# Denser dummy matmuls, sampling in order of need, and attention and experts rebuilt on values plus one

**Profile.** One profiled execution on the slowest core, in us unless ns is written; L12 is line 12 of the kernel. 1 busy time (PEld: TensorE's weight loads), 2 busy tenths in 40 slices (PEclk: granted clock), 3 DMA queues, 4 the chain that ended last, 5 costly groups with the idle time before them and its releaser, 6 DMA issues.

```text
span 106.9 us, 1448 instructions
## 1 busy us (share of the span) xinstructions
PE 78.2 (73%) x533; PEld 65.0 (61%) x533; DVE 67.1 (63%) x127; ACT 30.8 (29%) x66; POOL 44.1 (41%) x73
## 2 busy tenths in 40 slices
PE   3797999489801995599399965979448899957820
PEld 3696499389602994599399954956124588933400
DVE  2046200427968999907828934882997268989990
ACT  0441000696991410100740002154934130101100
POOL 6019999700526999999300000000003300494440
PEclk9999999999985599859999999999975555695555
DMA  0214300028400000000000000000000000000022
GB/s 26 83 32 92 62 8 0 6 65 257 123 0 3 0 0 0 0 0 6 3 0 0 0 0 3 6 0 0 0 0 0 0 6 0 0 0 0 3 46 53
DMA packets 5115, 2.36 MB, mean 22 GB/s; under 512 B 4290, under 2 KB 4643, under 8 KB 5107
## 3 DMA queue, kind: packets, MB, share of 16 engines
q1 hardware_dynamic: 4675, 2.06, 8.1%
q10 hardware_dynamic: 432, 0.20, 0.7%
HBM read 0.81 MB, written 0.26 MB: 10 GB/s over the span
## 4 chain that ended last, share of the span: by engine, by line
PE 40%; DVE 35%; ACT 11%; issue 6%; DMA 3%; DVEq 1%; POOL 1%; POOLq 0%
DVE image_all L936 8%; PE ps L580 7%; PE ps L492 7%; PE ps L532 5%; DVE prod L288 4%; DVE att_d L1084 4%; DMA x_rows<-in_x 3%; ACT absoff L777 2%; DVE image_all L1132 2%; PE ps L592 2%; ACT hat L781 2%; PE ps L692 2%; PE ps L522 2%; PE ps L654 2%; DVE prod L1167 2%
## 5 line engine op out<-in xcount | busy, mean ns | idle before, releaser
L580 PE MATMUL ps<-wide_ident,prod 128*128 128x128 f32 x81 | 13.0, 334 | 9.5 <-DVE prod L288 9.5
L580 PEld LDWEIGHTS ps<-wide_ident,prod 128*128 128x128 f32 x81 | 12.2, 178 | 10.3 <-DVE prod L288 5.6
L936 DVE TENSOR_TENSOR image_all<-ps,images 128x1024 f32<-128x1024 f32 (+3 forms) x8 | 14.2, 1818 | 6.4 <-PE ps L580 6.4
L492 PE MATMUL ps<-wide_ident 128*128 128x128 f32 x70 | 14.4, 367 | 1.8 <-POOL wide_ident L367 1.8
L492 PEld LDWEIGHTS ps<-wide_ident 128*128 128x128 f32 x70 | 12.8, 270 | 4.0 <-issue 2.2
L476 POOL TENSOR_TENSOR prod<-prod,tok 128x256 f32<-128x256 f32 x2 | 1.9, 964 | 30.3 <-DVE prod L1091 30.3
L592 PE MATMUL ps<-wide_ident,image_all 128*128 128x128 f32 x100 | 12.0, 274 | 0.0
L592 PEld LDWEIGHTS ps<-wide_ident,image_all 128*128 128x128 f32 x100 | 11.0, 141 | 0.2 <-DVE image_all L936 0.2
L483 POOL TENSOR_TENSOR image_all<-image_all 128x512 f32<-128x512 f32 (+1 forms) x6 | 6.0, 1008 | 11.1 <-DVE image_all L1132 10.9
L284 POOL TENSOR_TENSOR my<-prob,hat 128x384 f32<-128x384 f32 x8 | 7.8, 1000 | 2.3 <-DVE ps L284 2.3
L288 DVE TENSOR_TENSOR prod<-ps,hat 128x1152 f32<-128x1152 f32 x6 | 7.9, 1351 | 0.4 <-ACT ps L797 0.3
(11 more groups left out here) (171 smaller groups left out, 131.4 us busy)
## 6 DMA issues: line engine op xcount, KB each, us to landing
images<-images SPq DMA_DIRECT2D x2, 300.0 KB, 4.1
images<-images SPq DMA_DIRECT2D x2, 280.0 KB, 3.5
x_tok<-in_x SPq DMA_DIRECT2D x4, 64.0 KB, 2.3
out_dram<-prod SPq DMA_DIRECT2D x3, 64.0 KB, 2.2
x_rows<-in_x SPq DMA_DIRECT2D x1, 128.0 KB, 2.7
x_rows<-in_x ACTq DMA_DIRECT2D x1, 128.0 KB, 3.1
expert<-in_expert_w SPq DMA_DIRECT2D x4, 32.0 KB
out_dram<-prod ACTq DMA_DIRECT2D x1, 64.0 KB, 2.5
```

The costliest lines, as they stand in the source:

```text
L492: pe.matmul(pbank(bank, P), ident, ident, start=True, stop=True)
L580: ins = pe.matmul(coef_rows(ty, tx, tx + 1), prod[:, ky, dy, kx * D + dx, :], ident, start=first[tx // 4], stop=((ky, dy) == PAIRS_OF_ROW[ ...
L936: v.tensor_tensor(taps[:, ty % SLOTS, t0:t1, :, :], bcast(coef_rows(ty, t0, t1).rearrange("p (t j) -> p t j", j=P), 2, GC), images[:, t0:t ...
```

**Timings so far.**

| | us |
|---|---|
| median of 3 runs | 107.4 |
| lowest and highest run | 107.09, 108.33 |
| the profiled execution | 108.61 |
| its span, first to last instruction | 106.9 |
| mean granted clock of TensorE in it | 0.837 |

**Task.**

```
g = group_norm(x)                                   # each channel of an image on its own
x_proj = g @ w_in + b_in
x1 = gelu(layer_norm(depthwise_conv3x3(g)))
offset, mask = x1 @ w_off + b_off, softmax over 9 taps(x1 @ w_msk + b_msk)
conv = (sum over 9 taps of mask * bilinear_sample(x_proj, tap + offset)) @ w_out + b_out
x = x + conv                                        # per pixel and per group of 4 channels
t = layer_norm(x as 256 tokens per image)
a = softmax(t @ t.T) @ t
t2 = x + a
r = layer_norm(t2)
gates = top-2 of softmax(r @ router_w + router_b) over 8 experts, scaled to sum 1
out = t2 + sum over experts of gate * (r @ expert_w + expert_b)
```

**Change tried.** Up to the sampling: the dummies at the start go from 3, 3, 2 to 5, 5, 4. 26 new ones follow the projection ("hats"). The turn of `vec_rows` moves ahead of the second dummies, the turn of the layer norm's vectors and its copy behind the convolution. In the sampling weights and products change places so that each is made when the next tap row needs it. `flag` is made before `products(3)`, the image's turn and its copy come later.

In attention: GpSimd makes `tok_q` = normalised tokens plus one, which `weighted` takes as values. As the normalised tokens of a row sum to zero over the 32 channels, the sum over channels of the attended values is 32 times the row's sum of exponentials, so `attended` gets the divisor from what it reads anyway, and `row_sums` goes. The one is taken off again (in `tok_c`, and for the residual in `tok` by GpSimd). The order on VectorE now finishes group 0's norm first. `scores` runs image by image.

In the experts: the router and the experts work on the centred tokens, not the normalised ones; the deviation goes into `logit` and into the gates (`gate_s`). `choose` runs once for both groups, the router's bias is added by VectorE. The sum over experts is done by TensorE (`sum_experts`, eight accumulating matmuls with the identity for each part) in the bank that holds the residual and the chosen bias, ScalarE copies the result out (`keep_result`). GpSimd's pair sums, VectorE's last reduction and `finish` go. The dummies in attention and experts go, 18 new ones ("choice") stand ahead of the turn of the gates.

```diff
-PAIRS_OF_ROW = tuple(tuple((ky, ty - ky) for ky in range(K) if 0 <= ty - ky < D) for ty in range(TW))
+PAIRS_OF_ROW = (((0, 0),), ((0, 1), (1, 0)), ((0, 2), (2, 0), (1, 1)), ((2, 1), (1, 2)), ((2, 2),))
-WARM = {"start": 3, "group sums": 3, "squares": 2, "normalised": 1, "layer norm": 0,
-        "projection weights": 1, "token norm": 12, "lnT": 2, "second norm": 3,
-        "second norm, last group": 6, "ln2T": 2}
+WARM = {"start": 5, "group sums": 5, "squares": 4, "normalised": 1, "hats": 26, "layer norm": 0,
+        "projection weights": 1, "token norm": 11, "choice": 18}
+        LOGITS = (1, 0)
+        EXPERT = (7, 5, 6, 1, 0, 7, 5, 6)
 # gpsimd
+                g.wait_ge(tok_normed, ga + 1)
+                g.tensor_scalar(tok_q[:, t, :], tok_ln[:, t, :], 1.0, None, ALU.add).then_inc(values_ready, 1)
+                g.tensor_scalar(tok[:, t, :], tok[:, t, :], -1.0, None, ALU.add).then_inc(values_ready, 1)
-            for pair in range(GA * GI // 2 - 1):
...
+            g.tensor_tensor(gate[:, :, :], second[:, :, :], bcast(top[:, 4, :], 2, NE), ALU.mult).then_inc(gate_ready, 1)
 # tensor, sampling
+            keep_warm(SPARE, WARM["hats"])
             add_weights(0)
             add_weights(1)
             add_taps(0)
             add_weights(2)
+            (the sum for flag)
             add_taps(1)
             add_weights(3)
+            add_weights(4)
             add_taps(2)
+            (wait for flag, image's four turns)
-            add_weights(4)
             add_taps(3)
             add_taps(4)
 # tensor, attention to the end
             for ga in range(GA):
                 pe.wait_ge(tok_normed, ga + 1)
                 channels_first(2 - ga, tok_ln, ga).then_inc(lnT_done, 1)
+                scores(ga)
+            weighted(0)
+            att_to_tokens(0)
+            weighted(1)
+            pe.wait_ge(tok2_centred, 1)
+            channels_first(2, tok_c, 0).then_inc(ln2T_done, 1)
+            att_to_tokens(1)
             pe.wait_ge(late_ready, 4)
             router(0)
+            pe.wait_ge(tok2_centred, 2)
+            channels_first(2, tok_c, 1).then_inc(ln2T_done, 1)
             router(1)
+            for n in range(3):
+                experts(n)
             residual(0)
             residual(1)
+            experts(3)
+            experts(4)
+            keep_warm(2, WARM["choice"])
+            turn_gates()
+            experts(5)
+            chosen_bias(0)
+            chosen_bias(1)
+            experts(6)
+            experts(7)
+            sum_experts(0, 0, 2)
+            sum_experts(0, 2, 4)
+            sum_experts(1, 0, 2)
+            sum_experts(1, 2, 3)
+            sum_experts(1, 3, 4)
+            def sum_experts(ga, q0, q1):
+                pe.wait_ge(gated_ready, ga * GI + q1)
+                total = pbank(PV + ga, GT * C).rearrange("p (h q c) -> p h q c", h=HALVES, q=GI)[:, :, q0:q1, :]
+                for e in range(NE):
+                    ins = pe.matmul(total, ident, gated[:, ga, q0:q1, :, e, :].rearrange("p q h c -> p h q c"),
+                                    start=False, stop=(e == NE - 1 and q1 == GI), skip_group_check=True)
+            def experts(n):
+                if n >= 5:
+                    pe.wait_ge(gated_ready, n - 4)
+                elif n >= 3:
+                    pe.wait_ge(logits_kept, n - 2)
...
 # vector, sampling
             products(0)
-            products(1)
             weights(3)
             weights(4)
+            products(1)
+            weights(5)
             products(2)
-            weights(5)
+            (flag)
             products(3)
-            products(4)
             (reciprocal rden)
-            (flag)
+            products(4)
 # vector, attention and experts
+                then(v.tensor_reduce(att_d[:, g], o, AX, ALU.add))
+                then(v.reciprocal(att_r[:, g], att_d[:, g]))
+                v.scalar_tensor_tensor(out=att[:, g, :], in0=o, scalar=float(C), in1=bcast(att_r[:, g], 2, C),
+                                       op0=ALU.mult, op1=ALU.mult).then_inc(att_ready, 1)
...
+            logits(0)
+            sum_squares(1, tok2_squared).then_inc(tok2_summed, 1)
+            logits(1)
+            choose()
             gated_experts(0)
-            choose(1)
             gated_experts(1)
```

More of the change, by code:

```diff
@@ L500, in _ @@
             ins.then_inc(xT_done, 1)
-            keep_warm(7, WARM["group sums"])
             pe.wait_ge(vec_in, 2 * 16)
@@ L504, in _ @@
                          ident[0:NP + 1, 0:NP + 1]).then_inc(vec_T, 1)
+            keep_warm(7, WARM["group sums"])
             def over_segments(at, even, odd):
@@ L601, in _ @@
             add_weights(2)
+            pe.wait_ge(over_ready, 1)
+            pe.matmul(ps[0:1, SPARE, 0:1], over_all[:, :], ones[:, 0:1], start=True, stop=True).then_inc(flag_sum, 1)
             add_taps(1)
+            add_weights(3)
+            add_weights(4)
+            add_taps(2)
+            pe.wait_ge(flag_ready, 1)
             for c in range(GC):
@@ L687, in experts @@
[L687 to L694 removed]
+                pe.wait_ge(att_ready, ga + 1)
@@ new lines, in residual, with turn_gates, chosen_bias @@
+                pe.matmul(pbank(PV + ga, GT * C), ident, tok2[:, ga * GT:(ga + 1) * GT, :], start=True, stop=False,
+                          skip_group_check=True)
+            def turn_gates():
+                pe.wait_ge(gate_ready, 1)
+                for ga in range(GA):
+                    ins = pe.transpose(ps[0:GT * NE, 2, (2 + ga) * P:(3 + ga) * P], gate[:, ga * GT:(ga + 1) * GT, :], ident)
+                ins.then_inc(gateT_done, 1)
+            def chosen_bias(ga):
+                pe.wait_ge(gateT_ready, 1)
+                pe.matmul(pbank(PV + ga, GT * C), gateT[:, ga, :], expert_b_bd[:, :, :], start=False, stop=False,
+                          skip_group_check=True)
@@ L1061, in by_deviation, with tokens @@
                 scale(ga, dst, normed)
-            v.wait_ge(x_tok_ready, 1)
-            for ga in range(GA):
+            def tokens(ga):
                 v.wait_ge(conv_out, ga + 1)
@@ new lines, in logits, with choose @@
+                v.tensor_tensor(logit[:, g, :], pbank(LOGITS[ga], GT * NE).rearrange("p (t e) -> p t e", e=NE),
+                                bcast(tok_r[:, g], 2, NE), ALU.mult).then_inc(logits_kept, 1)
+                v.wait_ge(logits_kept, ga + 1)
+                then(v.tensor_tensor(logit[:, g, :], logit[:, g, :], bcast(router_b_all[:, :], 1, GT), ALU.add))
+            def choose():
+                best, gap, e, total, rtotal, mark, scaled = (top[:, i, :] for i in range(7))
+                marks = lsame[:, :, :]
+                then(v.tensor_reduce(best, logit[:, :, :], AX, ALU.max))
+                then(v.tensor_tensor(l_rest[:, :, :], logit[:, :, :], bcast(best, 2, NE), ALU.subtract))
+                then(v.scalar_tensor_tensor(out=marks, in0=l_rest[:, :, :], scalar=0.0, in1=bcast(priority[:, :], 1, NT),
@@ new lines, in choose @@
+                then(v.tensor_tensor(second[:, :, :], marks, bcast(mark, 2, NE), ALU.is_equal))
+                v.wait_ge(rtotal_ready, 1)
+                v.tensor_tensor(scaled, rtotal, tok_r[:, :], ALU.mult)
+                then(v.tensor_tensor(second[:, :, :], second[:, :, :], bcast(e, 2, NE), ALU.mult))
+                v.tensor_tensor(second[:, :, :], first[:, :, :], second[:, :, :], ALU.add).then_inc(chosen, 1)
+                v.wait_ge(chosen, 1)
+                then(v.tensor_tensor(gate_s[:, :, :], second[:, :, :], bcast(scaled, 2, NE), ALU.mult))
```

266 lines of the change are left out of this document (104 added, 162 removed).

**Outcome.** New time over old: 0.945, so faster.

The changed kernel takes 101.65 us (median of 4 runs, 101.27 to 102.25), the kernel before, in the same comparison, 107.87 (107.09 to 110.94): a ratio of 0.945, 95% interval 0.935 to 0.955. The forecast was 99.1 with a range of 94.0 to 104.5. The profiled execution took 101.27 us, its span is 99.5 against 106.9. The kernel before scatters by 3.8 us from run to run; the ratios leave disturbed executions out.

The account below looks back on a forecast made before the run. No engine was taken as the bound, but who waits for whom and TensorE's clock level. Span 106.9 - 4.2 (start) - 5.9 (sampling) + 1.8 (end) = 98.6; + 1.7 - 1.2 = 99.1 us, range 94.0 to 104.5.

Parts of the forecast that it names:

- The start: Start up to the convolution: more dummies and moved turns raise TensorE's clock, convolution ends at 14.6, not 18.8: -4.2 us.
- The hats: The 26 dummies after the projection: nothing on the path, as the first product stands behind the third weights until 37.0.
- The order of need: Sampling: reordered weights and products remove VectorE's waits for TensorE; `samp` comes at 58.2, not 64.09: -5.9 us.
- rival (c): Sampling: the new order gains only a third, because TensorE passes its waits on: 103 us; chance 0.09.
- The bound of -6.5: Sampling: the most the new order could gain, -6.5 us, if TensorE ends with product 4.
- Rival (e): Sampling: transposes don't hold the clock, about 185 at 0.21 us bring `samp` near 74: 115 us; chance 0.02.
- Tokens and choice: Attention and expert choice: scores 0.95 us earlier, choice 4.8 us, gated experts end at 93.5 instead of 101.4.
- The end: Experts' end: sums on TensorE behind 18 dummies, clock falling near 83; kernel at 108.7 against 106.9: +1.8 us.
- Rival (a): Attention and choice: the clock does not fall before the choice, 3.6 us less, 95.5 us; chance 0.25.
- Rival (b): Start: the clock stays low despite the added dummies, +4.8, 103.9 us; chance 0.13.
- Rival (d): Experts' end: the clock stays at half through the sums, slower than before at 111 us; chance 0.06.
- the last step of the sum: From span to time: 98.6 plus 1.7 outside the span, less 1.2 for the median, gives 99.1 us.

Follow-up runs that it names:

- experiment 2: Changed kernel with the start's dummies back at 3, 3, 2 and both turns at their old places: 106.27 us, ratio 0.981.
- experiment 4: Changed kernel without the 26 dummies at the hats: 102.22 us, ratio 0.948.
- experiment 3: Changed kernel with the old order of weights, products, flag and image turn in the sampling: 109.2 us, ratio 0.996.
- experiment 6: Changed kernel with ten dummies in the attention's gaps on TensorE and 9 instead of 18 in the choice: 96.93 us, ratio 0.897.
- experiment 7: Changed kernel with the 18 dummies of the choice on 32 rows of the identity instead of 128: 109.02 us, ratio 1.002.
- second set: The changes in attention and experts; alone, with everything up to the sampling as in the kernel before: 113.19 us, ratio 1.048.
- first set: The changes up to the sampling; alone on the kernel before, with old attention and experts: 97.22 us, ratio 0.898.
- experiment 1: Two kernels, each with one half of the change: up to the sampling only, 97.22 us; attention and experts only, 113.19 us.
- experiment 8: Changed kernel with the last two partial expert sums, 64 columns each, as one on 128 columns: 100.62 us.

**Why the prediction was right, and where its terms were off.**

- *The start, -4.2.* It was -4.6, mostly by the mechanism given (experiment 2). `x_devsq` fell less than forecast, to 0.35.
- *The hats, 0.* Confirmed (experiment 4).
- *The order of need, -5.9.* -6.5 in the profile, about 5.5 by undoing it (experiment 3). The forecast's rival (c) falls. TensorE ended 1.5 us behind product 4, as laid out. The bound of -6.5 "if TensorE ends with product 4" was wrongly worked out: by the forecast's own layout (product 4 to 56.4) it would be -7.5, as the 1.8 us of branch is idle time too. The measured value came out at -6.5 with TensorE late.
- *Rival (e), that transposes keep the clock at half* (the sentence of the Trainium skill, "TensorE: Matmul & The Clock Gate", Part 4). The trace of the changed kernel without the hats' dummies disagrees too: there the clock rose at 32.9, in transposes of weights, and held through 20 us of which TensorE was busy 19.3 with transposes almost alone (experiment 4).
- *Tokens and choice.* Exponentials 0.95 us earlier, as worked out. The choice took 4.8 us as forecast, but not by its working: 18 operations at 0.29 and 0.03 between them are 5.8 us. There were 17, and three of them, on 16 elements, took 0.17 to 0.25, so that the value taken between the two old durations fitted by luck. GpSimd's "plus one" takes 0.86 us and not 0.4, beside the path.
- *The end, +1.8 with the gains of attention in it.* This is the term that was mis-sized: from `samp` to the end it measured +3.7. The mechanism was right: the clock fell at 70.6 (forecast: "near 83" less the 10.1 gained, 72.9), and the dummies stood in the gates' way. Experts 0 to 4 and the residuals took 6.1 us at half clock and not 4.6 (the forecast's own 2.9 at full clock doubled is 5.8). The clock then rose 2.6 us into the dummies and not 3.8, which gave part of it back: the dummies ended 0.8 us later behind the exponentials than reckoned. From there to the sums it took 3.3 us and not 2.5 (experts 5, the biases, and experts 6 and 7 together take 1.06 us each, one behind the other), and the sums 9.15 and not 8.8. Together that is 1.9 us, with 0.1 won up to the exponentials.
- *Rival (a)* did not happen: the four runs of the changed kernel have mean clocks of 0.940 to 0.946, where those of experiment 6 have 0.974 to 0.992. Experiment 6 shows what it is worth, 4.7 us against my 3.6. (The time of 105.1 in the forecast belongs to dummies that end at 90.5, not at 89.9.) *Rival (b)* did not happen, though the moment of the rise varies: with the same start, the second dummies took from 1.38 to 2.50 us in the profiled executions, which moves the convolution by up to 0.9 us. *Rival (d)* is what experiment 7 brings about in part: 109.0 us, with the clock at half through the dummies, the experts and the first 3.7 us of the sums, not through all of them.

How 99.1 came to be 101.65, 2.5 us less than measured: the three terms of the span leave only 0.9, as 1.9 too little for the end was made up for by 1.0 too little for the two gains. That is luck. The larger part, 1.6 us, is the last step of the sum. It took 1.2 us off because the profiled execution of before lay that far above its median, and the changed kernel's profiled execution lay 0.4 below its own.

What the forecast could have said more plainly: its own terms made the second set a loss (+1.8), so the first set alone should be faster than both. That holds (experiment 1).

Open: why the clock falls inside a busy projection in some executions and not in others (experiments 3 and 8). No run was made for it.

**What to carry to other kernels.**

Before dummies are placed, ask who waits for TensorE. 36 instructions that stood between ready gates and their turn cost about as much as the clock that they bought (0.8 us more than none). 38, of which 20 filled gaps of the attention in which TensorE waited anyway, won 3.9 us over none. When two sets of changes come together, sum each by itself, from its own start to its own end; here 11 us of gain hid 4 to 5 of loss. A sum moved to another engine is free only if that engine is not the one that ends last: before, 2.6 us of VectorE's work lay behind the last gated expert (101.4 to 104.0), and in the changed kernel it is 7.8 us of TensorE's sums.

**What had not been expected of the hardware.**

- Equal busy time did not give an equal clock: 36 dummies on 32 rows ran 7.8 us at half clock without raising it, 36 on 128 rows raised it after 2.6 us (experiment 7). It also fell in 3.2 us of mostly experts and biases on 32 and 64 rows at 96% busy (experiment 6).
- It fell inside a busy stretch on 97 rows too, the projection, in two of the profiled executions (experiments 3 and 8), and nothing here says why.
- An instruction of a float32 matmul cost the same for 64 columns as for 128, 0.11 us at full clock (1.74 us for 16 instructions saved, experiment 8). Its weight load has 128 columns in both cases, and TensorE's weight loads are busy 9.0 us of the 9.15; that they set the price is likely but was not tested.
- GpSimd took 0.86 us for adding a constant to 128x256 float32, where VectorE takes 0.42 for operations of this size.
